# Graph passes: a GpSimd clear of 1408 columns in the place of a wait for four gathers

**Profile.** One profiled execution on the slowest core, in us unless ns is written; L12 is line 12 of the kernel. 1 busy time (PEld: TensorE's weight loads), 2 busy tenths in 40 slices (PEclk: granted clock), 3 DMA queues, 4 the chain that ended last, 5 costly groups with the idle time before them and its releaser, 6 DMA issues. The chain is left out here.

```text
span 9090.8 us, 116515 instructions
## 1 busy us (share of the span) xinstructions
PE 5746.7 (63%) x27644; PEld 4854.5 (53%) x27645; DVE 3947.7 (43%) x10109; ACT 1584.4 (17%) x3574; POOL 5441.1 (60%) x5690
## 2 busy tenths in 40 slices
PE   3777777777761688870554544444443578898994
PEld 3555555555551577770333333333332478888884
DVE  4566666777775300004444433343332422222225
ACT  1122222122210233330000000000000233333331
POOL 3666666666665466656666666666665256666662
PEclk7778787887885799995777767676666678878876
DMA  3333333333333244443333222222220022222335
GB/s 110 91 89 90 89 89 87 89 89 88 89 79 95 85 145 141 144 129 112 88 89 89 85 79 80 80 80 80 80 80 6 24 69 64 64 65 65 65 66 163
DMA packets 426058, 793.32 MB, mean 87 GB/s; under 512 B 129162, under 2 KB 267134, under 8 KB 425684
## 3 DMA queue, kind: packets, MB, share of 16 engines
q0 software_dynamic: 235504, 474.87, 21.0%
q1 hardware_dynamic: 190436, 317.20, 10.5%
HBM read 720.67 MB, written 70.98 MB: 87 GB/s over the span
## 5 line engine op out<-in xcount | busy, mean ns | idle before, releaser
L1151 PE MATMUL g_pM<-g_G,g_S 128*128 x3328 | 1217.0, 544 | 1540.0 <-ACTq L1045 1153.5
L831 POOL DMA_INDIRECT g_G<-table,X x1664 | 1582.6, 951 | 918.2 <-issue 449.1
L841 POOL DMA_INDIRECT g_G<-table,g_IDX x1616 | 1540.1, 953 | 887.3 <-issue 480.8
L1151 PEld LDWEIGHTS g_pM<-g_G,g_S 128*128 128x128 f32 x3328 | 932.0, 287 | 1825.0 <-issue 1622.5
L1119 PE MATMUL g_pM<-g_G,g_S 128*128 128x260 f32 x3328 | 1255.3, 536 | 671.9 <-DVE acc L948 640.6
L1695 POOL DMA_INDIRECT q_G<-table,slot x1072 | 1039.2, 969 | 637.8 <-issue 288.3
L1119 PEld LDWEIGHTS g_pM<-g_G,g_S 128*128 128x128 f32 x3328 | 810.2, 262 | 967.9 <-DVE acc L948 745.0
L618 POOL DMA_INDIRECT slots<-sort_PAIR,sort_ADDR x1024 | 1013.3, 990 | 507.3 <-issue 310.5
L956 DVE TENSOR_TENSOR acc<-g_pM,acc 128x256 f32 x1664 | 698.0, 419 | 1354.5 <-PE g_pM L1151 773.2
L948 DVE TENSOR_TENSOR acc<-g_pM,acc 128x260 f32 x1664 | 712.3, 428 | 268.3 <-PE g_pM L1119 80.9
L936 DVE TENSOR_SCALAR g_S<-iota,g_REL,g_WT 128x128 f32<-128x128 f32 x1664 | 597.3, 359 | 187.3 <-issue 171.6
(11 more groups left out here) (335 smaller groups left out, 6893.2 us busy)
## 6 DMA issues: line engine op xcount, KB each, us to landing
e_W<-in_L_ffn_W SPq DMA_DIRECT2D x210, 512.0 KB
sort_PAIR<-slot_rows SPq DMA_DIRECT2D x66, 512.0 KB
g_G<-table,X POOLq DMA_INDIRECT x1664
g_G<-table,g_IDX POOLq DMA_INDIRECT x1616
ys_all<-ew_Y SPq DMA_DIRECT2D x196, 128.0 KB
sm_Y<-ys_all SPq DMA_DIRECT2D x28, 896.0 KB, 10.3
q_ST<-slot_rows SPq DMA_DIRECT2D x34, 512.0 KB
sort_ADDR<-slot_rows SPq DMA_DIRECT2D x34, 512.0 KB
```

The source lines that it names most:

```text
L831: pool.indirect_dma_start(G[:, r, u, :], None, table, bass.IndirectOffsetOnAxis(ap=IDX[:, k * GRP + u:k * GRP + u + 1].bitcast(U32), axis= ...
L841: pool.indirect_dma_start(G[:, r, u, :], None, table, bass.IndirectOffsetOnAxis(ap=IDX[:, g * GRP + u:g * GRP + u + 1].bitcast(U32), axis= ...
L1151: m = pe.matmul(pM[r % 2 * 2 + half][:, u % HG, :], S[:, r, u, :], rows.rearrange("p a d -> p (a d)"), start=True, stop=True)
```

**Timings so far.**

| what | value |
| --- | --- |
| time, median of 3 runs | 9079.85 us (9076.25 to 9084.71) |
| the profiled execution | 9092.58 us, span 9090.8 us |
| GpSimd busy | 5441.1 us (60%) |
| TensorE matmul busy | 5746.7 us (63%) |
| VectorE busy | 3947.7 us (43%) |
| gathers of the first pass (L831) | 1664, 951 ns each |
| gathers of the second pass (L841) | 1616, 953 ns each |

**Computes.**

```python
# first layer: attention over the edges, 4 heads (self loops are added)
e = leaky_relu(a_src[src] + a_dst[dst]); p = exp(e - m[dst])
alpha = p / (segment_sum(p, dst) + 1e-16)
x = x + relu(segment_sum(alpha * h[src], dst) + bias)
...
# third layer: weighted sums over the edges
neighbor = segment_sum(edge_val[:, None] * emb[src], dst)
out = leaky_relu(emb @ W1.T + b1 + (neighbor + neighbor * emb) @ W2.T + b2)
x = x + out / max(norm(out), 1e-12)
```

**Change tried.** A scratch tile of 128 x 1408 f32 is added to each pass. In the middle of a group GpSimd no longer waits for the landing of its first four gathers; it clears the scratch tile. Before a clear it waits for the clear of the group before, which is ordered ahead of it on the same engine.

```diff
-    names = ["loaded", "onehot", "added"]
+    names = ["loaded", "onehot", "added", "idle"]
...
         S = sc.sb(f"{tag}_S", [P, RINGS, GRP, P])
+        IDLE = sc.sb(f"{tag}_IDLE", [P, 1408])
...
             def step_attending(k):
...
                     if u == HG - 1:
-                        pool.wait_ge(gather_done[r], (k // RINGS + rounds0) * 16 * GRP + 16 * HG)
+                        at_least(pool, s["idle"], k)
+                        pool.memset(IDLE[:, :], 0.0).then_inc(s["idle"], 1)
...
             def step_placing(g):
...
                     if u == HG - 1:
-                        pool.wait_ge(gather_done[r], (g // RINGS + rounds0) * 16 * GRP + 16 * HG)
+                        at_least(pool, s["idle"], g)
+                        pool.memset(IDLE[:, :], 0.0).then_inc(s["idle"], 1)
```

**Predicted.** It took GpSimd's issue of gathers to bound both graph passes: 0.38 us saved in each of 410 groups, 156 us, less a little given back in the first pass, gave 8935 us, range 8840 to 9050 us.

**After the run.** The kernel now needs 3.2% more time.

| what | before | after |
| --- | --- | --- |
| time, median (lowest to highest) | 9080.7 us (9073.87 to 9093.31) | 9366.45 us (9352.37 to 9389.99) |
| ratio, 95% interval | | 1.0316 (1.0304 to 1.0328) |
| profiled span, mean granted clock | 9090.8 us, 0.764 | 9372.4 us, 0.758 |
| GpSimd's stop in the middle of a group, median | 2.08 us | 1.45 us |
| a group of the first pass | 12.02 us | 13.05 us |

The account below looks back on a forecast made before the run.

Parts of the forecast that it names:

- Both graph passes are bound by GpSimd's issue of gathers: Both graph passes: GpSimd's issue of gathers sets the pace, so its saving per group comes off the end almost in full.
- The stop would be 1.50 to 1.94 us: GpSimd in mid-group, both passes: a clear of 1.34 us and the gaps around it replace about 2.1 us of waiting.
- 0.14 to 0.58 us saved a group: Both passes: GpSimd's shorter stop saves this in each of 410 groups, 57 to 238 us in all.
- The idle time before VectorE and TensorE: Second pass: TensorE idles 7.52 us per group until rows land; first pass: VectorE mostly waits for rows too.
- The way to the slower side: Mid-group: clear stretched to 2.0 us beside busy VectorE, stop 0.22 us longer, about 9170 us; chance of slower 0.10.
- A backlog of gathers: Gathers piling up after the wait is removed: thought unlikely, as the stop keeps about its length; no size or chance given.

**Why the prediction missed.**

**The main cause.** GpSimd's stop did get shorter, by 0.63 us a group, but the loop of the other engines became longer with it: a group of the first pass took 13.05 us where it had taken 12.02. Before the change, a signal of TensorE, mostly the one that lets VectorE begin a group, came over 1 us late about once a group (207 times over 208 groups), and in 203 of those cases it arrived while GpSimd paused, nearly always in its stop of 2.08 us. With a stop of 1.45 us half of the late ones missed the stop, 101 came over 3 us late (28 before), and the lateness over the first pass grew from 517.6 to 735.2 us. That is 218 us more, where the pass became 215 us longer; the two agree, though not all of a lateness need fall on the path. Shown is that the clear's length alone turns the loss on and off: with the clear lengthened from 1408 to 2112 columns, so that the stop was 2.04 us again, the kernel took 9079.29 us and the lateness was 526.7 us; with 1760 columns and 1.74 us it took 9263.73 us. That the late signal carries the loss is read from the traces; no run moved that signal alone. Nor does the clear's length change the stop alone: GpSimd's own loop goes with it, 11.8 us a group with a stop of 2.04 us, 11.5 with 1.74 and 11.2 with 1.45. With a clear of 316 columns behind every gather GpSimd took 12.13 us a group, no stop was longer than 0.54 us, and the kernel took 9122.65 us, so one long stop is not needed where GpSimd does not run ahead of the others. Why a run of gathers holds up TensorE's signal, or the product that raises it, the records do not tell.

**Step by step.**

- *Both graph passes are bound by GpSimd's issue of gathers, so what GpSimd saves per group comes off the end almost in full.* This step failed, and it decided the sign. TensorE held GpSimd up for only 33.5 us in the first pass, and that was read as a proof that GpSimd sets the pace. In the second pass GpSimd waited for no consumer at all, and afterwards it waited 205.1 us. That GpSimd hardly waits does not tell how much faster its consumers could go. In the first pass GpSimd needed 8 x 0.95 + 7 x 0.30 + 2.08 = 11.8 us for a group, and a group took 12.02 us, so its waits were few and there was still little to gain. With half of the gathers left out the consumers went to 10.87 us a group, so their own pace was not fixed. A GpSimd freed of all stops needed 10.0 us, waited for TensorE 463.2 us in the first pass, and a group took 12.51 us: all the time saved, and more, came back as waits.
- *The stop would be 1.50 to 1.94 us, and 0.14 to 0.58 us saved a group.* The upper end of the stop was added up wrongly: a clear of 1.34 us, up to 0.30 us ahead of it and 0.16 us behind it make 1.80 us, not 1.94, and so 0.28 to 0.58 us saved, 115 to 238 us. The stop was 1.45 us, and 0.63 us was saved, 0.05 us more than the upper bound. A clear took 1.29 us (1.34 expected), began with no gap behind the gather, and left 0.17 us to the next. Times 410 groups this would have been 258 us faster; the kernel became 286 us slower.
- *The idle time before VectorE and TensorE was put down to rows that had not landed.* For TensorE in the second pass this was so: ScalarE's word that the rows have landed ended 1153.5 of its 1540.0 us. For VectorE it failed. In the first pass VectorE's idle time of 509.8 us before its first step of a group was ended by the landing in only 22.3 us of it; 465.5 us stood under "remote", a releaser that the profile does not name. For 376.0 us of that, a signal of TensorE is recorded in the last 0.1 us before VectorE began; the rest has no such record. So where GpSimd was thought to hold VectorE up, TensorE's signal did.
- *The way to the slower side: a clear stretched by half beside a busy VectorE, about 9170 us.* The clear was not stretched, 1290 ns in both passes. With the clear kept and the wait put back behind it the kernel took 9092.94 us, so the clear itself costs at most 0.3%. The slower side came by another way, which the prediction did not have.
- *A backlog of gathers is unlikely, as the stop stays of about the same length.* There was none, though the stop became 30% shorter: the transfers of a gather ended about 1.5 us after the end of its issue in both traces, and from 900 to 1500 us the transfer engines' share fell from 0.33 to 0.30.

**TensorE's clock** does not rank the kernels. From 900 to 1500 us the granted clock was 0.80 before, 0.78 after and 0.75 without clear and wait, in shares of its higher level, 2.4 GHz; the last of these was yet 155 us faster than after. The windows of the kernel before, of that after, without clear and wait, and with half the gathers (us, then busy us and count of PE, PEld, DVE, ACT, POOL, then granted clock, DMA share, GB/s):

```profile
900.00:1500.00 600.00, 451.21 (x2005) 352.27 (x2004) 375.15 (x857) 125.50 (x224) 378.80 (x400) 0.80 0.33 89
...
900.00:1500.00 600.00, 409.88 (x1848) 319.29 (x1847) 344.96 (x786) 117.82 (x210) 407.88 (x415) 0.78 0.30 82
...
900.00:1500.00 600.00, 462.15 (x1925) 359.73 (x1924) 359.55 (x819) 120.60 (x217) 364.98 (x385) 0.75 0.32 85
...
900.00:1500.00 600.00, 484.16 (x2291) 374.10 (x2290) 451.47 (x991) 141.24 (x247) 215.49 (x229) 0.85 0.19 51
```

Without clear and wait a matmul took 462.15 / 1925 = 240 ns, where it was 225 ns before (451.21 / 2005) and 222 ns after (409.88 / 1848). That may be a part of its 12.51 us, of which late signals explain some; no run shows it. With half the gathers the clock was 0.85 and a matmul took 484.16 / 2291 = 211 ns. Over the 40 matmuls of a group, 14 ns each are at most 0.56 us of the 1.15 us by which a group was shorter there, so that run does not give all of its gain to the gathers.

**What stays open.** Why TensorE's signal is held up while gathers are issued 0.30 us apart, and is not with 0.54 us between them, was not isolated: leaving gathers out takes issue and traffic away together. The second pass was not tried by itself either. It took 59 us more, GpSimd waited 205.1 us for SyncE's word that a buffer is free, and TensorE's signals over 1 us late went from 64 to 170. TensorE's own wait there changed its cause: of 1653.2 us, 912.5 ended with VectorE's one-hots, where ScalarE's word of the landing had ended most of it. The clear's hold on the one-hots does not explain that, as with neither clear nor wait they ended 870.0 of 1599.5 us.

**What to carry to other kernels.**

An engine that hardly ever waits for its consumers is not thereby the only limit: compare its own loop, summed from its rows, with the time that a round takes, and ask what shows that the consumers could go faster. Where nothing does, a gain on one side may be taken back by the other. A wait that orders nothing can still set a rhythm; before it is taken out, look at what the other engines do inside it, here VectorE's first step, which began in the stop in 168 of 208 groups. When the idle time of a consumer ends on a releaser that the profile does not name, find out which signal that is before its wait is put down to the data.

**What the runs showed of the hardware.**

- TensorE's signals came late beside gathers issued 0.30 us apart, and hardly ever with 0.54 us between them: 207 of 655 recorded against 2 of 724 over 1 us late in the first pass. Both kernels issue the same 1664 gathers there.
- The transfers of a gather ended 1.48 us after the end of its issue (median of the first pass), in every one of these kernels; the last recorded update that tells of the landing of four came 1.82 us after the fourth.
- GpSimd's clears of f32 took 379 ns for 316 columns, 1290 for 1408, 1583 for 1760 and 1877 for 2112. A gather followed them after 0.17 us, where it followed another gather after 0.30 us.
- A clear holds up VectorE's one-hots of the second pass, a mean of 359 ns before. With clears of 2112 columns, VectorE's groups by shape show 569 ns:

```profile
L939 DVE TENSOR_SCALAR g_S<-iota,g_REL,g_WT 128x128 f32<-128x128 f32 x1664 | 789.8, 569 | 194.0 <-issue 171.0 <-DMA g_WT<-planned 21.1 <-PE g_pM L1154 1.4
```

That is 8 x 0.21 = 1.68 us more in a group, beside a clear of 1.88 us, and the adds between them went from 419 to 510 ns. Yet that kernel was as fast as before: in the second pass VectorE still had 1206.7 us of idle time before its adds. The Trainium skill, "Trainium Architecture — The Big Picture", section "🎯 What this means for kernel authors", says that on the engines' side of SBUF only the port pair shared by VectorE and GpSimd contends, as an exclusive lock. The trace agrees for this pair of operations: of the one-hots of the second pass none ended inside any of the 202 clears, while the clear stayed at 1877 ns in both passes.
